# Narrow scattered rows, the filter product in the message stage, and a second layer norm made chunk by chunk inside the update

### What is the reference?

```python
h = max(layernorm(x), 0)
m = relu(concat(h[src], edge_attr_128) @ W1.T + b1) @ W2.T + b2
agg = segment_sum(m, dst)
h_new = GRU(agg, h)                              # gates r, z, n
x = x + h + gamma * (h_new - mean) * rsqrt(var + eps) + beta
h = max(layernorm(x), 0)
hs = h[:, :128] @ w_s / sqrt(128);  hv = einsum(h[:, 128:], w_v) / sqrt(128)
s, v = hs[dst], hv[dst]                          # 32 channels; v has 3 components
hid = softplus(edge_attr_20 @ W1 + b1) - log 2   # (E, 32)
Wf = (hid @ W2 + b2) * edge_weight               # (E, 32, 6); 4 of 6 are used
edge = products of (s, v), Yr (edge_attr_4) and Wf
agg = segment_sum(edge, src)                     # grouped by the other end
x = x + ssp(agg @ w_o1 / 8) @ w_o2 / sqrt(128)   # and the same for vectors, without ssp
```

### What was edited?

The rows that are scattered hold 40 numbers in place of 136: the 32 hidden activations after the softplus, Y, key and target. The step's filter product and its copy out of PSUM are gone from the update; the hidden product gives edges on partitions, with the bias as a row of ones. In the message stage VectorE transposes a group's hidden activations in 32x32 blocks, TensorE makes the filters of the next group in PSUM (2 matmuls for the bias, 24 of 32x32 weights and 128 columns per group), and VectorE's products read the filters there. The second layer norm and the table of a chunk are made in pieces at set places within the next chunk of the update; the last chunk's come after it.

```diff
-ROW = 136
+ROW = 40
+YC, KEY, TO = 32, 36, 37
...
-        fw1 = sb("fw1", [GT * R, P])
-        fb1 = sb("fb1", [P, 1])
-        fw2 = sb("fw2", [P, GT * P])
+        fw1 = sb("fw1", [GT * R + 1, P])
+        fw2 = sb("fw2", [P, P])
...
+        std1 = work[:, 1, 0:NC]
+        tab1 = [work[:, 1, 256 + q * P:256 + (q + 1) * P] for q in range(2)]
+        stage1 = [scratch[:, KC * NTL * q:KC * NTL * (q + 1)].rearrange("p (k n) -> p k n", k=KC) for q in range(2)]
...
+        a2 = a1 + MR * G2T * P
+        hid_turned = [big[:, a2 + q * G2T * F:a2 + (q + 1) * G2T * F] for q in range(2)]
...
+        flt = [pairs[q][:, 0:G2T * P].rearrange("p (t r) -> p t r", t=G2T) for q in range(2)]
...
             def scatter(s, f, nq, p, uses):
                 gp.wait_ge(t_place, s + 1)
-                gp.wait_ge(f_rowy, s + 1)
-                gp.wait_ge(f_roww, s + 1)
+                gp.wait_ge(f_hid, s + 1)
                 gp.sem_inc(pool_passed, 1)
                 for q in range(nq):
                     for j in range(GT):
                         gp.indirect_dma_start(rows_d[:, :], bass.IndirectOffsetOnAxis(ap=place[:, p, q, j:j + 1], axis=0),
-                                              frow[p][:, q, j, :], None).then_inc(f_st[p], 16)
+                                              frow[p][:, q * GT + j, :], None).then_inc(f_st[p], 16)
...
-            def filters_out(k, f, nq, p, uses):
-                act.wait_ge(f_w, k + 1)
-                act.wait_ge(f_rowy, k + 1)
-                s.activation(frow[p][:, 0:nq, :, 0:P], pair_banks[:, 0:nq * GE].rearrange("p (q t r) -> p q t r", q=nq, t=GT),
-                             ACT.Copy).then_inc(f_roww, 1)
...
+            def square1(c):
+                sq_c = aggT[:, :, ds((0 if isinstance(c, int) and c == NCH - 1 else c + 1) * NC, NC)]
+                act.wait_ge(ln[1]["dev"], c + 1)
+                s.activation(sq_c, aggT[:, :, ds(c * NC, NC)], ACT.Square).then_inc(ln[1]["sq"], 1)
+
+            def root1(c):
+                act.wait_ge(ln[1]["var"], c + 1)
+                s.activation(std1, banks[7][:, 256:256 + NC], ACT.Sqrt, bias=epsb[:, :]).then_inc(ln[1]["std"], 1)
+
+            def rectify1(c):
+                act.wait_ge(ln[1]["norm"], c + 1)
+                s.activation(hT[:, :, ds(c * NC, NC)], aggT[:, :, ds(c * NC, NC)], ACT.Relu).then_inc(ln[1]["done"], 1)
+                need(act, tb[1]["mm"], c)
+                for q in range(2):
+                    last = s.activation(stage1[q], aggT[:, :, ds((2 * c + q) * NTL, NTL)], ACT.Relu)
+                last.then_inc(tb[1]["stage"], 1)
+
+            def tiles_out1(c):
+                act.wait_ge(tb[1]["mm"], c + 1)
+                for q in range(2):
+                    need(act, tb[1][f"st{q}"], 16 * c)
+                    s.activation(tab1[q][0:NTL, :], banks[7][0:NTL, q * P:(q + 1) * P], ACT.Copy, scale=float(P) ** -0.5).then_inc(tb[1]["out"], 1)
+                for q in range(2):
+                    act.wait_ge(tb[1]["out"], 2 * c + q + 1)
+                    act.dma_start(G_d[ds((2 * c + q) * NTL, NTL), :], tab1[q][0:NTL, :]).then_inc(tb[1][f"st{q}"], 16)
...
-                    beside(fine_out, k, 0, n)
+                    normed = not isinstance(c, int) or c > 0
+                    fine_out(*step(n, 0))
+                    if j == 2 and normed:
+                        root1(c - 1)
                     if not isinstance(n, int) or n > 0:
                         gates_out(n - 1, (j - 1) % 2, (j - 1) % KC)
-                    beside(filters_out, k - 2, 0, n - 1)
+                    if j == 1 and normed:
+                        square1(c - 1)
+                    if j == 3 and normed:
+                        rectify1(c - 1)
                     s.preload_act_table_set("natural_log_exp_and_others")
                     hidden_softplus(*step(n, 0))
                     fine_out(*step(n, 1))
-                    beside(filters_out, k - 1, 1, n - 1)
                     if j == KC - 1 and not last:
                         aggregates_out(c + 1)
                     hidden_softplus(*step(n, 1))
+                    if j == KC - 1 and normed:
+                        tiles_out1(c - 1)
...
-            norm_and_table(1, P, float(P) ** -0.5)
...
             def settle(s, f, nq, p, uses):
                 need(dve, f_st[p], 128 * uses)
-                row = frow[p][:, 0:nq, :, :].rearrange("p q t r -> p (q t) r")
-                v.tensor_copy(row[:, :, P:P + 4], y4[:, ds(f * GT, nq * GT), :])
-                v.tensor_copy(row[:, :, P + 4], src_f[:, ds(f * GT, nq * GT)])
-                v.tensor_copy(row[:, :, P + 5], dst0[:, ds(f * GT, nq * GT)]).then_inc(f_rowy, 1)
+                row = frow[p][:, 0:nq * GT, :]
+                v.tensor_copy(row[:, :, YC:YC + 4], y4[:, ds(f * GT, nq * GT), :])
+                v.tensor_copy(row[:, :, KEY], src_f[:, ds(f * GT, nq * GT)])
+                v.tensor_copy(row[:, :, TO], dst0[:, ds(f * GT, nq * GT)])
                 dve.wait_ge(t_low, 2 * s + 2)
                 dve.wait_ge(t_rank, 2 * s + nq)
                 v.tensor_tensor(place[:, p, 0:nq, :], before[:, p, 0:nq, :], rank[:, p, 0:nq, :], ALU.add).then_inc(t_place, 1)
+                dve.wait_ge(f_pos, s + 1)
+                dve.wait_ge(f_soft, 3 * s + 3)
+                h = [x[p][:, 0:nq * P].rearrange("p (t f) -> p t f", f=F) for x in (hid, hid_abs)]
+                v.scalar_tensor_tensor(row[:, :, 0:F], h[0], -LOG2, h[1], ALU.add, ALU.add).then_inc(f_hid, 1)
...
+            def less_mean1(c):
+                dve.wait_ge(ln[1]["mean"], c + 1)
+                v.tensor_tensor(aggT[:, :, ds(c * NC, NC)], xT[:, :, ds(c * NC, NC)], banks[7][:, 0:NC].unsqueeze(1).broadcast_to([P, KC, NC]),
+                                ALU.subtract).then_inc(ln[1]["dev"], 1)
+
+            def scaled1(c):
+                dve.wait_ge(ln[1]["std"], c + 1)
+                v.reciprocal(std1, std1).then_inc(ln[1]["rstd"], 1)
+                dve.wait_ge(ln[1]["rstd"], c + 1)
+                v.tensor_tensor(aggT[:, :, ds(c * NC, NC)], aggT[:, :, ds(c * NC, NC)], std1.unsqueeze(1).broadcast_to([P, KC, NC]), ALU.mult).then_inc(ln[1]["norm"], 1)
...
             update_begin(N1, 1, KC - 1)
-            hidden_sum(*step(N1, 1))
             update_end(N1, 1, KC - 1, NCH - 1)
+            less_mean1(NCH - 1)
             ranks(*last_step, 0)
             settle(*step(N1, 1))
             hidden_max(*last_step)
             own_offset(*last_step)
-            hidden_sum(*last_step)
+            scaled1(NCH - 1)
             settle(*last_step)
-            dve.wait_ge(d_x1, NCH * KC)
-
-            layer_norm(1, lambda c: None)
...
-            def products(row, ft, pr, t):
+            def products(filters, ft, pr, t):
                 s2 = ft[:, :, 0:F].unsqueeze(2).broadcast_to([P, t, 2, F])
                 vec = ft[:, :, F:P].rearrange("p t (c f) -> p t c f", c=3)
 
-                def flt(k):
-                    return row[:, :, k * F:(k + 1) * F].unsqueeze(2).broadcast_to([P, t, 3, F])
+                def flt_k(k):
+                    return filters[:, :, k * F:(k + 1) * F].unsqueeze(2).broadcast_to([P, t, 3, F])
 
                 def by_c(first):
                     return pr[:, :, first * F:(first + 3) * F].rearrange("p t (c f) -> p t c f", c=3)
 
                 v.tensor_tensor(pr.rearrange("p t (k f) -> p t k f", f=F)[:, :, 0:8:7, :], s2,
-                                row[:, :, 0:P].rearrange("p t (k f) -> p t k f", f=F)[:, :, 0:4:3, :], ALU.mult)
-                v.tensor_tensor(by_c(1), vec, flt(1), ALU.mult)
-                return v.tensor_tensor(by_c(4), vec, flt(2), ALU.mult)
+                                filters.rearrange("p t (k f) -> p t k f", f=F)[:, :, 0:4:3, :], ALU.mult)
+                v.tensor_tensor(by_c(1), vec, flt_k(1), ALU.mult)
+                return v.tensor_tensor(by_c(4), vec, flt_k(2), ALU.mult)
+
+            def turn_hidden(g, u, n):
+                dve.wait_ge(m_ld[u], 16 * n)
+                need(dve, m_flt, g - 1)
+                v.transpose(hid_turned[u % 2].rearrange("p (t f) -> p t f", f=F), rows[u][:, :, 0:F]).then_inc(m_turn, 1)
...
-            def message_dve(g, u, n, first=False):
+            def message_dve(g, u, n, first=False, last=False):
                 dve.wait_ge(m_rel, g + 1)
                 need(dve, m_seg, g - MR + 1)
                 need(dve, m_msg, g - 1)
...
                                 rel2[:, ds(g * G2T, G2T)].unsqueeze(2).broadcast_to([P, G2T, W2]), ALU.is_equal).then_inc(m_hit, 1)
                 if not first:
                     flip(g - 2, (u - 2) % MU)
-                dve.wait_ge(m_ld[u], 16 * n)
+                if not last:
+                    turn_hidden(g + 1, (u + 1) % MU, n + (u + 1) // MU)
                 dve.wait_ge(m_hit, g + 1)
                 v.tensor_tensor(ohy[u % MR].rearrange("p t (c w) -> p t c w", c=4), hit[u % 2].unsqueeze(2).broadcast_to([P, G2T, 4, W2]),
```

(179 more changed lines are left out.)

10 lines of the change are left out of this document (3 added, 7 removed).

### What did one profiled run look like?

How to read it: one execution, slowest core, us unless ns; L and a number is a source line. 1 busy time by engine, 2 the same in 40 slices (tenths; PEclk the granted TensorE clock), 3 DMA queues, 4 the chain that set the end, 5 groups by cost and what they waited for, 6 DMA issues and landing times.

```text
span 1596.1 us, 28217 instructions
## 1 busy us (share of the span) xinstructions
PE 1116.7 (70%) x8462; PEld 691.6 (43%) x8462; DVE 900.1 (56%) x2496; ACT 479.4 (30%) x905; POOL 993.8 (62%) x1024
## 2 busy tenths in 40 slices
PE   2965999999999899989898898883333333333346
PEld 1522554444444466655565565462222222222222
DVE  5764777777777566665665657544444444444432
ACT  1212544444544333433334434442000000000002
POOL 0025677777777327674766767744777777777740
PEclk9987999999999899998999999875555555555558
DMA  3027788888888633232333333214333333333211
GB/s 137 26 60 240 230 280 274 276 278 276 276 276 274 209 101 105 85 109 76 100 101 86 110 97 109 86 39 111 103 101 100 100 102 100 95 95 101 80 27 64
DMA packets 132383, 219.36 MB, mean 137 GB/s; under 512 B 23731, under 2 KB 75653, under 8 KB 131945
## 3 DMA queue, kind: packets, MB, share of 16 engines
q0 software_dynamic: 46656, 128.79, 25.9%
q1 hardware_dynamic: 81929, 82.03, 18.0%
q10 hardware_dynamic: 3744, 7.92, 1.5%
HBM read 190.32 MB, written 28.32 MB: 137 GB/s over the span
## 4 chain that ended last, share of the span: by engine, by line
POOL 30%; issue 15%; PE 14%; DVE 2%; DMA 2%; ACT 2%; POOLq 0%; DVEq 0%; SPq 0%; ACTq 0%
POOL hT L471 18%; POOL rows_d L413 11%; PE bank L1349 3%; PE bank L1335 3%; PE pair_banks L1257 2%; DMA rows_d<-frow_t,place 1%; PE bank L1336 1%; PE pair_banks L1256 1%; PE bank L1436 1%; DMA hT<-G_d,idx 1%; PE bank L1250 0%; PE bank L1157 0%; PE bank L1176 0%; DVE big L720 0%; PE bank L1438 0%
## 5 line engine op out<-in xcount | busy, mean ns | idle before, releaser
L471 POOL DMA_INDIRECT hT<-G_d,idx x324 | 342.4, 1057 | 102.1 <-issue 98.4
L1265 PE MATMUL bank<-w1e,ea 128*128 128x512 f32 x648 | 303.9, 612 | 49.1 <-DMA ea<-eaT_in 28.3
L1398 PE MATMUL bank<-big 128*32 128x64 f32 (+1 forms) x1728 | 99.6, 341 | 202.1 <-DVE big L1055 202.1
L413 POOL DMA_INDIRECT rows_d<-frow_t,place x164 | 166.2, 1013 | 111.4 <-ACT frow_t L570 58.3
L413 POOL DMA_INDIRECT rows_d<-scratch,place x160 | 161.4, 1009 | 81.0 <-issue 46.9
L1265 PEld LDWEIGHTS bank<-w1e,ea 128*128 128x128 f32 x648 | 116.9, 192 | 177.9 <-issue 106.3
L426 POOL DMA_INDIRECT work<-P_d,idx x164 | 156.4, 954 | 51.5 <-issue 42.2
L426 POOL DMA_INDIRECT xT<-P_d,idx x160 | 152.2, 952 | 55.7 <-issue 43.9
L1052 DVE TENSOR_TENSOR big<-hT,big 128x384 f32<-128x384 f32 x54 | 30.8, 570 | 260.0 <-DMA hT<-G_d,idx 260.0
L1398 PEld LDWEIGHTS bank<-big 128*32 128x32 f32 x1728 | 75.3, 153 | 226.3 <-DVE big L1055 124.2
L881 DVE TENSOR_TENSOR work<-work,bank 128x512 f32<-128x512 f32 x164 | 105.5, 681 | 71.6 <-DMA work<-P_d,idx 41.2
(11 more groups left out here) (217 smaller groups left out, 1719.0 us busy)
## 6 DMA issues: line engine op xcount, KB each, us to landing
big<-rows_d SPq DMA_DIRECT2D x54, 408.0 KB, 3.7
ea<-eaT_in SPq DMA_DIRECT2D x81, 256.0 KB, 4.4
key_row<-keys_in SPq DMA_DIRECT2D x81, 256.0 KB, 3.5
big<-gates_in ACTq DMA_DIRECT2D x19, 328.0 KB
hT<-G_d,idx POOLq DMA_INDIRECT x324
xT<-xT_in SPq DMA_DIRECT2D x2, 2500.0 KB, 10.2
work<-fT_in SPq DMA_DIRECT2D x160, 20.0 KB
work<-P_d,idx POOLq DMA_INDIRECT x164, 3.9
```

The source lines that it names most:

```text
L413: gp.indirect_dma_start(rows_d[:, :], bass.IndirectOffsetOnAxis(ap=place[:, p, q, j:j + 1], axis=0), frow[p][:, q, j, :], None).then_inc(f ...
L471: gp.indirect_dma_start(feat[u % MR][:, j, :], None, G_d[:, :], bass.IndirectOffsetOnAxis(ap=idx2[:, u % MR, j:j + 1], axis=0)).then_inc(m ...
L1265: mm(banks[j][:, :], ea[:, u % 2, j * P:(j + 1) * P], w1e[:, :], start=True, stop=True).then_inc(c_e, 1)
L1398: last = mm(seg2[u % MR][c * W2:(c + 1) * W2, 0:P if c == 0 else 2 * F], ohy[u % MR][:, j, c * W2:(c + 1) * W2], part[:, 0:4, :] if c == 0 ...
```

### How fast was the old version?

| | |
|---|---|
| Time, median of 3 runs | 1597.53 us (1591.74 to 1597.95) |
| Profiled execution, its own time | 1597.89 us |
| Its span | 1596.1 us |
| Busy: PE / PEld / DVE / ACT / POOL | 1116.7 / 691.6 / 900.1 / 479.4 / 993.8 us |

### What happened to the run time?

Faster: a run takes 6.6% less time than it did.

The changed kernel takes 1493.3 us (median of 4 runs, 1491.4 to 1493.37) against 1597.74 us for the kernel before beside it: a ratio of 0.9338, 95% interval 0.9292 to 0.9385.

A forecast was written before the change was run, and what follows sets the result against it. GpSimd was taken to be close to the limit in the update, held up by TensorE, and to bound the message stage. Minus 40, minus 22 and plus 3 us sum to minus 59 us: 1538 us, range 1512 to 1577.

The forecast's parts named there:

- The update: In the update, nearly all GpSimd scatter waits for ScalarE's copy of the filters would go: minus 40 us.
- Row width: In the update, narrower rows would not shorten a scatter: indirect DMAs take 1.06 us at 512 bytes, 1.01 at 544.
- The end of the update: Between last scatter and first gather, mostly the second norm, 36 us would shrink to about 14: minus 22 us.
- The message stage: GpSimd's gathers bound this stage, 8.2 us per group of six; VectorE and PE have room: plus 3 us.
- The way to the other side: In the message stage, filter blocks run one by one, 10.1 us per group: near 1790 us; chance of slower 0.10.

### Why was the prediction wrong in size?

The direction and two of the three mechanisms were right; the range was missed since one of the three terms had the wrong sign and another was too small. The forecast was 59 us less, the traces show 104.8 less; 36.9 of the 45.8 us between them lie in the message stage.

- **The update (forecast -40 us: GpSimd's scatters, 1.32 us each, would no longer wait for ScalarE's copy of the filters out of PSUM).** The waits for that copy were 46.7 us of the update before and are gone. With the norm left out of the update and the rest as changed, the scatters ran from first to last in 433.1 us in place of 473.3, 40.2 less. With the norm's pieces in the update GpSimd waits 16.1 us for VectorE's settling of steps (3.4 without them), and 31.5 us remain. The term was right for the first half of the change; the price of the second half, 8.7 us, was left out.
- **Row width (forecast: no effect on a scatter).** This was right: a scatter took 1012 ns with 544-byte rows and 1016 with 160-byte rows. The 1.06 us of a gather of 512-byte rows, which the forecast set beside them, was a mean with the stall of the message stage in it; undisturbed such a gather takes 0.944 us.
- **The end of the update (forecast -22 us, with 14 us left between last scatter and first gather).** It went from 37.7 to 6.1 us. The last chunk's norm is hidden altogether, its table lands 0.2 us before the last scatter is issued, and the row load, which the forecast put into the remainder, overlaps the key load (issued at 1026.7 us, while the key load lands at 1028.0). With the norm put back behind the update the gap was 36.4 us: it was the norm. This term was too small by 9.6 us.
- **The message stage (forecast +3 us: 8.2 us per group of six as GpSimd's own pace, "with no wait but issue").** This is the step that failed. The pace held a wait that the profile books as busy time: in every group one gather of six started while VectorE multiplied two inputs from SBUF (most often in the third of the group's filter products) and took 1.47 us for 0.94, and it pushed the next one into VectorE's product with Y, which reads two inputs from SBUF too, mostly for 1.03 us. The change moved one input of the filter products, the filters, to PSUM, and the gathers' mean went from 1056 to 952 ns, 33.9 us over the stage: 26.5 from gathers started within the third product, 7.0 since the next ones now start beside the product with Y. Two runs show that this is the cause: with the filters copied back into SBUF, and all else as changed, the mean was 1058 ns and the kernel took 1523.3 us, 30.0 more; with only the row loads made as narrow as after the change the kernel before stayed at 1596.7 us and its gathers at 1056 ns. The Trainium skill's page "SBUF — State Buffer" (Who interferes with whom) states that a VectorE instruction with two SBUF inputs contends with a GpSimd instruction that reads SBUF; the traces agree for a gather, whose offsets lie in SBUF, 1.474 us against 0.943 with one input in PSUM. Which of a gather's accesses is held up no run shows.
- **The way to the other side (the filter matmuls of 32x32 weights would run one after another, 24 of 420 ns per group, and the time would be near 1790 us).** They overlap: 2496 matmuls of 323 ns were 102.8 us of busy time, about 2.0 us per group, and TensorE is busy 264.79 of 396 us in the stage. The profile lists 48 for the 24 that are written, which the forecast's 10.1 us per group did not count: one after another they would have taken about 15.5 us (48 times 323 ns).

The outcome, then: of 104.8 us in the traces 33.9 are the gathers that VectorE's products of two SBUF inputs no longer hold up, 31.5 the scatters that no longer wait for filters (less the norm's pieces), 31.6 the norm that no longer stands between update and message stage; 2.8 before the first scatter and 5.1 in the tail differ by as much between other runs (577.1 to 590.6 us, 53.6 to 60.6 us) and are not put down to the change. The tail was longer where TensorE's granted clock in it was lower: 53.7 us at 0.84, 58.8 at 0.73, 60.6 at 0.69.

### What carries over to other kernels?

Where GpSimd issues indirect DMAs without a pause, look at the spread of their durations and not only at the mean: a long one at a fixed place of each turn can be a stall within "busy", and the other engine's timeline beside it suggests the cause. Here an operand in PSUM was worth 33.9 us of 104.8, although it made the product that reads it no shorter (0.75 us in the mean before and after). Before a stage is called bound by an engine's own pace, compare its shortest instruction with its mean.

### Of the hardware, not expected

- A GpSimd indirect DMA that starts within a VectorE instruction with two SBUF inputs is long by about what is left of it: 0.56 us where 0.60 was left until the next instruction. One that starts at its very beginning is not: in the kernel before, three gathers that started 7 to 21 ns into the third product took 0.94 us, those from 25 ns on 1.49 to 1.55, and the 9 that started 1 to 32 ns into the first product took 0.944. With the filters copied back into SBUF the three that started 62, 65 and 115 ns into the first product were long (1.26 to 1.31 us), so it is the start that matters and not the product; why these first tens of nanoseconds differ stays open. In turn a gather that already runs did not hold VectorE: in the kernel before, the product with Y took 0.911 us in the 47 turns in which a gather was under way at its start, and 0.923 in the other 7. The scatters meet the same: 12 started within a 128x320 tensor_tensor of two SBUF inputs in the kernel before and took 1.221 us in the mean for 0.97, and 12 that started within one of the same size with an input in PSUM took 0.970.
- TensorE's clock shows its two levels, 2.4 and 1.2 GHz, in the update once the filter products are gone. In the changed kernel the granted clock is 0.88 from 600 to 1000 us (0.97 before), and after an idle time of 8.23 us eight matmuls took 3.64 us, twice as long as eight of the same form 4 us later (1.85 us; timeline of TensorE):

```profile
963.93 0.37 PE L1277 MATMUL pair<-ident,oh_fine 128*128 128x128 bf16 x2 [8.23 <-DVE lows L863]
964.10 3.64 PE L1404 MATMUL pair<-hT,big 128*128 128x250 f32 x8
...
968.21 1.85 PE L1404 MATMUL pair<-hT,big 128*128 128x250 f32 x8
```
